# Routing of a mixture of experts in blocks of 32 partitions

### What does this kernel compute?

```python
def _layernorm(x, axis=-1, eps=1e-05):
    m = jnp.mean(x, axis=axis, keepdims=True)
    v = jnp.var(x, axis=axis, keepdims=True)
    return (x - m) / jnp.sqrt(v + eps)
...
    h = jnp.einsum('bnd,ed->bne', x, fc_in_w) + fc_in_b
    alph = jax.nn.sigmoid(alpha_train)[:, None]
    w_eff = w * jnp.clip(d, 0.0, 1.0) @ w.T
    def euler_step(h, _):                       # 8 steps, dt = 1/8, x0 = x
        ax = jnp.einsum('nm,bmd->bnd', adj_mx, h)
        f = alph * 0.5 * (ax - h) + h @ w_eff - h + x0
        return (h + dt * f, None)
...
    logits = tokens @ router_w.T                # 8 experts
    probs = jax.nn.softmax(logits, axis=-1)
    rw, re = jax.lax.top_k(probs, 2)
    rw = rw / jnp.maximum(rw.sum(-1, keepdims=True), 1e-12)
    combine = jnp.zeros((N, E)).at[jnp.arange(N)[:, None], re].set(rw)
    out = tokens
    for e in range(E):
        h = jax.nn.gelu(tokens @ w1[e] + b1[e], approximate=False)
        out = out + combine[:, e:e + 1] * (h @ w2[e] + b2[e])
...
    x = x + gnn(_layernorm(x), adj, ...)        # x is (16, 512, 128), adj (512, 512)
    x = x + ffn(_layernorm(x), ...)
```

### What was edited?

The router's columns become the stationary operand: for each of four quarters (two batch entries, two halves of 256 tokens) a 128x128 weight holds the 16 columns in its own block of 32 and zeros elsewhere, and the transposed tokens move, 256 columns at a time. VectorE transposes the result, and later the gates, in 32x32 blocks. The gates so lie in four quarters of 32 partitions by 256 tokens. The b2 product and the last group's row spreading are done in halves of 256 columns, with weights that are zero outside the quarter. ScalarE makes one copy of the gates in place of two. The gate rows are stored by four transfers in place of two. In the last group's iteration ScalarE's tanh comes behind the copy of the sum. R is 32 and H is 256.

```diff
...
         bias = sb("bias", [P, NT, BABY, D])
         w1s = sb("w1s", [P, 2, E, D], F32R)
         w2s = sb("w2s", [P, 2, E, D], F32R)
-        b2s = sb("b2s", [GB * V, GB, D], F32R)
-        rts = sb("rts", [P, C], F32R)
-        pick = sb("pick", [GB * V, C], F32R)
+        b2s = sb("b2s", [P, GB, 2, D], F32R)
+        rts = sb("rts", [P, 2 * P - R], F32R)
+        quarters = sb("quarters", [P, GB, 2])
+        pick = sb("pick", [P, 2, E], F32R)
         rank_i = sb("rank_i", [P, T, E], I32)
         rank = sb("rank", [P, T, E])
         nhalf = sb("nhalf", [P, T])
...
         zT_next = sb("zT_next", [P, 2, N], F32R)
         rt = sb("rt", [P, 6, T, E])
         rm = sb("rm", [P, 10, T])
-        cc = sb("cc", [P, T, 5, E])
-        combT = sb("combT", [GB * V, N], F32R)
-        comb_out = sb("comb_out", [GB * V, N])
+        lgT = sb("lgT", [P, T, R])
+        cc = sb("cc", [P, T, 4, E])
+        combT = sb("combT", [P, H], F32R)
+        comb_out = sb("comb_out", [P, H])
         work = sb("work", [P, 5, N])
         hid = work[:, 0:2]
         scaled = work[:, 2:5]
...
         yT = sb("yT", [P, N])
         outs = sb("outs", [P, GB, NT, D])
-        b2_raw = yT[0:GB * V, :].rearrange("p (s b c) -> p s b c", s=2, c=D)
-        b2_high = outs[0:GB * V, 0, 0:GB, :]
+        alpha_rows = outs[0:NT, 0, 3, :]
+        rows = outs[0:E + 2 + E, 0, 1, :]
+        b2_raw = yT[:, 0:2 * D].rearrange("p (s c) -> p s c", c=D)
+        b2_high = outs[:, 0, 0, :]
+        b2_top = outs[:, 0, 1, :]
         ident_dt = outs[:, 0, GB, :]
         v2_diag = outs[:, 1]
...
         def q_tile(i):
             return (i // 2) % GB, 2 * (i // 4) + i % 2
+
+        def quarter(b, half):
+
+            return R * (2 * b + half)
         def zt_part(s, b):
...
             load_x(0)
             sp.dma_start(w_raw[:, 1, :], fc_w).then_inc(fc_in, 16)
             sp.wait_ge(b2_zero, 1)
-            for b in range(GB):
-                for k in range(4):
-                    r = b * V + k * E
-                    sp.dma_start(b2_raw[r:r + E, k // 2, b, :], b2).then_inc(b2_in, 16)
+            for r in range(0, P, R):
+                for k in range(3):
+                    sp.dma_start(b2_raw[r + k * E:r + (k + 1) * E, k // 2, :], b2).then_inc(b2_in, 16)
             def replicate(h, k, count, b, e):
...
             def expert_weights(h, g=None):
-                sp.wait_ge(ct_copied, h + 1)
+                sp.wait_ge(comb_ready, h + 1)
                 for b in range(GB):
-                    sp.dma_start(comb_rows[bass.ds(h, 1), b, :, :].rearrange("o e n -> (o e) n"),
-                                 comb_out[b * V + 4 * E:(b + 1) * V, :]).then_inc(comb_stored, 16)
+                    for half in range(2):
+                        last = quarter(b, half) + R
+                        sp.dma_start(comb_rows[bass.ds(h, 1), b, :, half * H:(half + 1) * H].rearrange("o e n -> (o e) n"),
+                                     comb_out[last - E:last, :]).then_inc(comb_stored, 16)
                 if g is not None:
                     sp.wait_ge(q_ready, T * g + T)
                 else:
                     sp.wait_ge(sc_ready, ITEMS * h)
-                sp.wait_ge(comb_stored, 32 * h + 32)
+                sp.wait_ge(comb_stored, 64 * h + 64)
                 if g is not None:
                     replicate(h, 0, 2, 0, 0)
                     replicate(h, 1, 4, 0, 2)
...
             def copy_comb(h):
-                act.wait_ge(ct_mm, h + 1)
-                if not (isinstance(h, int) and h == 0):
-                    act.wait_ge(comb_stored, 32 * h)
-                high(comb_out[:, :], bank[CT_BANK][0:GB * V, :]).then_inc(ct_copied, 1)
-                high(combT[:, :], bank[CT_BANK][0:GB * V, :]).then_inc(ct_high, 1)
+                act.wait_ge(comb_ready, h + 1)
+                high(combT[:, :], comb_out[:, :]).then_inc(ct_high, 1)
             def item_high(h, i):
                 act.wait_ge(sc_ready, ITEMS * h + i + 1)
...
                 item_high(h, ITEMS - 1)
                 if more:
                     high_x0t(g + 1)
-                elif g is not None:
+                copy_sum(h, 1)
+                if g is not None and not more:
                     route_tanh(g)
-                copy_sum(h, 1)
             def iteration(g, first=False, final=False):
                 if not first:
...
                 low_x0t(0, b, X0_SETUP)
             for i in range(3, STEPS):
                 sum_powers(i)
-            v.tensor_copy(pick[:, :], ident[0:GB * V, 0:C])
-            step(v.tensor_copy(rts[:, 0:E], cols[:, RT_COL:RT_COL + E]))
-            low(rts[:, E:C], cols[:, RT_COL:RT_COL + E], rts[:, 0:E])
+            both = ident[:, 0:2 * R].rearrange("p (k r) -> p k r", r=R)
+            v.tensor_tensor(pick[:, :, :], both[:, :, 0:E], both[:, :, E:2 * E], ALU.add)
+            v.tensor_reduce(quarters[:, :, :], ident[:, :].rearrange("p (b h r) -> p b h r", b=GB, r=R), AX.X, ALU.add)
+            first = P - R
+            v.tensor_scalar(rts[:, 0:first], ident[:, 0:first], 0.0, None, ALU.mult)
+            v.tensor_scalar(rts[:, first + C:], ident[:, C:], 0.0, None, ALU.mult)
+            step(v.tensor_copy(rts[:, first:first + E], cols[:, RT_COL:RT_COL + E]))
+            low(rts[:, first + E:first + C], cols[:, RT_COL:RT_COL + E], rts[:, first:first + E])
             for c in range(BABY):
                 dve.wait_ge(fr_mm, c + 1)
...
                 low((w1s, w2s)[k][:, 1], w12_raw[:, k], (w1s, w2s)[k][:, 0])
             def split_b2():
-                dve.wait_ge(b2_in, 16 * 4 * GB)
+                dve.wait_ge(b2_in, 16 * 3 * (P // R))
                 step(v.tensor_copy(b2_high.bitcast(F32R), b2_raw[:, 1]))
                 step(v.tensor_tensor(b2_high, b2_raw[:, 1], b2_high, ALU.subtract))
-                step(v.tensor_copy(b2s[:, :, :], b2_raw[:, 0]))
-                v.tensor_tensor(b2s[:, :, :], b2s[:, :, :].bitcast(FP32), b2_high, ALU.add).then_inc(small_ready, 1)
+                step(v.tensor_copy(b2_top.bitcast(F32R), b2_raw[:, 0]))
+                step(v.tensor_tensor(b2_top, b2_top, b2_high, ALU.add))
+                for b in range(GB):
+                    for half in range(2):
+                        last = v.tensor_scalar(b2s[:, b, half, :], b2_top, quarters[:, b, half:half + 1], None, ALU.mult)
+                last.then_inc(small_ready, 1)
             def per_token(k):
...
             def route_start(h):
                 dve.wait_ge(lg_mm, h + 1)
-                lg = bank[LG_BANK][:, 0:T * C].rearrange("p (t s e) -> p t e s", s=2, e=E)
-                routed(h, 1, v.tensor_reduce(rt[:, 2], lg, AX.X, ALU.add))
-                routed(h, 2, v.tensor_reduce(rm[:, 0, :], rt[:, 2], AX.X, ALU.max))
-                routed(h, 3, v.tensor_tensor(rt[:, 0], rt[:, 2], per_token(0), ALU.subtract))
+                routed(h, 1, v.transpose(lgT[:, :, :].rearrange("p t r -> p (t r)"), bank[LG_BANK][:, 0:H]))
+                lg = lgT[:, :, 0:C].rearrange("p t (s e) -> p t e s", s=2)
+                routed(h, 2, v.tensor_reduce(rt[:, 2], lg, AX.X, ALU.add))
+                routed(h, 3, v.tensor_reduce(rm[:, 0, :], rt[:, 2], AX.X, ALU.max))
+                routed(h, 4, v.tensor_tensor(rt[:, 0], rt[:, 2], per_token(0), ALU.subtract))
             def route_on(h, part):
...
                 else:
-                    routed(h, 14, v.tensor_tensor(rt[:, 4], rt[:, 0], rt[:, 5], ALU.add))
-                    routed(h, 15, v.tensor_copy(cc[:, :, 0:4:2, :].bitcast(F32R), twice(rt[:, 4])))
-                    v.tensor_copy(cc[:, :, 4, :], rt[:, 4])
-                    v.tensor_tensor(cc[:, :, 1:4:2, :], twice(rt[:, 4]), cc[:, :, 0:4:2, :],
-                                    ALU.subtract).then_inc(comb_ready, 1)
+                    routed(h, 15, v.tensor_tensor(cc[:, :, 3, :], rt[:, 0], rt[:, 5], ALU.add))
+                    routed(h, 16, v.tensor_copy(cc[:, :, 0:4:2, :].bitcast(F32R), twice(cc[:, :, 3, :])))
+                    routed(h, 17, v.tensor_tensor(cc[:, :, 1, :], cc[:, :, 3, :], cc[:, :, 0, :], ALU.subtract))
+                    if not (isinstance(h, int) and h == 0):
+                        dve.wait_ge(comb_stored, 64 * h)
+                        dve.wait_ge(ct_high, h)
+                    v.transpose(comb_out[:, :], cc[:, :, :, :].rearrange("p t k e -> p (t k e)")).then_inc(comb_ready, 1)
             def low_z(g, b, banks=ZT_BANK):
                 dve.wait_ge(zt_hi, GB * g + b + 1)
...
             def logits(h):
                 pe.wait_ge(zt_lo, GB * h + GB)
-                for t in range(T):
-                    for s in range(2):
-                        c = slice((t // GB) * P, (t // GB + 1) * P)
-                        last = pe.matmul(bank[LG_BANK][:, t * C:(t + 1) * C], zt_part(s, t % GB)[:, c], rts[:, :],
-                                         start=(s == 0), stop=(s == 1))
+                for b in range(GB):
+                    for half in range(2):
```

(76 more changed lines are left out.)

### What does the profiler show before the change?

The page is one execution under the profiler, slowest core; times in us unless marked ns, Lnnn a source line. Parts: engine busy times, 40 slices in busy tenths (PEclk is TensorE's granted clock), DMA queues, the critical chain, the costliest instruction groups (busy, mean ns, idle before and its releaser), DMA issues.

```text
span 559.7 us, 9276 instructions
## 1 busy us (share of the span) xinstructions
PE 546.2 (98%) x3023; PEld 474.7 (85%) x3023; DVE 433.3 (77%) x1113; ACT 307.2 (55%) x533; POOL 53.5 (10%) x42
## 2 busy tenths in 40 slices
PE   5999999999999999999999999999999999999797
PEld 4778988988899788988899788987899788987585
DVE  6989687689667986689667995689667994489695
ACT  6313433578354863568354873578354872258484
POOL 1102011110110101110110101110110101010100
PEclk9999999999999999999999999999999999999899
DMA  3120010370104400370105500270104400260141
GB/s 125 44 70 1 0 40 1 116 225 1 37 2 178 159 19 19 104 236 0 37 2 164 173 19 19 81 251 8 38 2 155 145 19 21 70 233 1 41 188 39
DMA packets 25759, 43.15 MB, mean 77 GB/s; under 512 B 1462, under 2 KB 20236, under 8 KB 23820
## 3 DMA queue, kind: packets, MB, share of 16 engines
q1 hardware_dynamic: 25740, 42.91, 23.1%
HBM read 38.45 MB, written 4.46 MB: 77 GB/s over the span
## 4 chain that ended last, share of the span: by engine, by line
PE 90%; DVE 5%; issue 1%; ACT 1%; DMA 1%; POOL 0%; SPq 0%
PE bank L967 28%; PE bank L969 27%; PE bank L968 27%; PE bank L1092 2%; DVE scs L544 2%; PE bank L986 1%; PE bank L1112 1%; DVE work L836 1%; PE bank L1106 1%; DMA work<-in_adj_dram 1%; PE bank L995 1%; PE bank L1147 1%; PE bank L1121 1%; PE bank L1099 1%; DVE x L573 0%
## 5 line engine op out<-in xcount | busy, mean ns | idle before, releaser
L478 ACT ACTIVATE work<-bank,cols 128x512 f32<-128x512 f32 x128 | 87.1, 680 | 18.2 <-PE bank L969 18.1
L367 ACT ACTIVATE scs<-work 128x512 fp32r<-128x512 f32 x132 | 83.3, 632 | 25.0 <-DVE work L836 24.1
L544 DVE TENSOR_TENSOR scs<-work,scs 128x512 fp32r<-128x512 f32 x132 | 89.8, 681 | 1.9 <-ACT scs L367 0.5
L967 PE MATMUL bank<-M,GT 128*128 128x384 f32 x192 | 65.7, 342 | 0.0
L969 PE MATMUL bank<-M,GT 128*128 128x384 f32 x192 | 65.0, 339 | 0.0
L968 PE MATMUL bank<-M,GT 128*128 128x384 f32 x192 | 65.0, 338 | 0.0
L836 DVE TENSOR_TENSOR work<-work,GT 128x512 f32<-128x512 f32 x90 | 60.8, 681 | 2.6 <-ACT work L478 2.1
L544 DVE TENSOR_TENSOR GT<-bank,GT 128x512 fp32r<-128x512 f32 x48 | 32.3, 688 | 37.8 <-ACT GT L367 37.5
L367 ACT ACTIVATE GT<-bank 128x512 fp32r<-128x512 f32 x48 | 27.5, 593 | 61.5 <-PE bank L969 59.1
L893 DVE TENSOR_TENSOR Q<-bank,bias 128x384 f32<-128x384 f32 x64 | 35.6, 557 | 32.8 <-PE bank L969 31.9
L337 POOL TENSOR_TENSOR rstd<-ve,nhalf 128x8 f32<-128x8 f32 x16 | 30.6, 1910 | 292.5 <-DVE ve L564 292.5
(11 more groups left out here) (182 smaller groups left out, 1267.8 us busy)
## 6 DMA issues: line engine op xcount, KB each, us to landing
GT<-comb_rows SPq DMA_DIRECT2D x8, 1536.0 KB, 7.1
Q<-comb_rows SPq DMA_DIRECT2D x16, 512.0 KB, 6.1
GT<-comb_rows SPq DMA_DIRECT2D x7, 1024.0 KB, 6.3
xn<-in_x_dram SPq DMA_DIRECT2D x16, 256.0 KB, 7.5
out_dram<-outs SPq DMA_DIRECT2D x16, 256.0 KB, 2.3
GT<-comb_rows SPq DMA_DIRECT2D x7, 512.0 KB, 4.3
work<-in_adj_dram SPq DMA_DIRECT2D x4, 256.0 KB, 3.3
work<-in_L_ffn_w_dram SPq DMA_DIRECT2D x2, 512.0 KB, 6.3
```

Of the source, the lines that this page charges most:

```text
L367: return nc.scalar.activation(dst, src, ACT.Copy)
L478: nc.scalar.activation(hid[:, i % 2, :], bank[UP_BANK[i % 3]][:, :], ACT.Gelu, bias=cols[:, B1_COL + e:B1_COL + e + 1]).then_inc(gelu_done, 1)
L544: return v.tensor_tensor(dst, src, hi.bitcast(FP32), ALU.subtract)
L967: pe.matmul(dst, wh, xh, start=start, stop=False)
```

### How fast was the old version?

| what | value |
|---|---|
| time, median of 3 runs | 561.58 us (561.27 to 563.02) |
| the profiled execution: its own time, its span | 561.54 us, 559.7 us |
| TensorE (PE) busy | 546.2 us, 98% of the span |
| VectorE (DVE) busy | 433.3 us, 77% |
| ScalarE (ACT) busy | 307.2 us, 55% |
| GpSimd (POOL) busy | 53.5 us, 10% |
| mean granted TensorE clock | 0.996 of full speed |
| TensorE idle before the transposes of the output (L1112), for ScalarE's copy | 2.9 us, 2 times |
| TensorE idle before the gate rows of the last group (L1121), for ScalarE's copy | 1.2 us, once |
| all other TensorE idle time listed by the waits | 5.9 us, all before the loop |
| steps between matmuls of 384 columns, 480.09 to 481.86 us (10 steps) | 0.18 us each |

### What did the forecast say?

TensorE, busy 98% of the span and never waiting in the loop, was taken as the bound. 8 x 0.9 less 0.5, plus 7 x 0.43, plus 1.2, is 10.9 us off 561.6: 550.7 us, range 548.0 to 555.5.

### Faster or slower?

New time over old: 0.9824, so faster.

The changed kernel takes 551.96 us (median of 6 runs, 551.33 to 553.18) and the kernel before 562.11 us (560.50 to 563.55, 6 runs). The ratio is 0.9824, with a 95% interval of 0.9802 to 0.9845: 1.8% faster. The two profiled executions have spans of 551.4 us and 559.7 us.

A forecast was written before the change was run, and what follows sets the result against it.

The forecast's parts named there:

- The logits: Eight matmuls of 256 columns replace sixteen on TensorE: 0.90 us a group for 1.81, saving 0.9 us in each of 8.
- The gates' transposes: Four transposes leave TensorE's queue: 0.61 us where one matmul of 0.18 us would stand, saving 0.43 us, counted 7 times.
- VectorE's two block transposes: Added VectorE work, 256 elements a partition each, taken at 0.41 us each from a copy out of PSUM.
- 5 us of room behind the first transpose: In the loop, splits behind the first one are ready about 5 us before TensorE reads them, so transposes have room.
- VectorE's splits: In the last group the last split ends only 0.4 us before TensorE needs it, losing about 0.5 us.
- ScalarE's new order: In the tail, ScalarE copies the sum before the tanh; counted as 1.2 us gained.
- The wait for the copy of the sum: TensorE's wait in the tail, 2.17 us, shrinks by about 1.5 us.
- the wait for the gates: In the tail, TensorE comes earlier to this wait, and the gates' VectorE chain is 0.5 us longer.
- the half clock fell behind the gates: In the tail, an idle TensorE may run slowly behind its wait for the gates; no separate size given.

### Why the prediction came out right, and which terms missed

**The main cause: less time in the queue of an engine that never waits.** TensorE was busy 98% of the span and had no wait inside the loop, as the prediction said. The time from the logits of one group to those of the next, called a period here, is 63.3 us before and 61.9 us after: 1.44 us less in each of the six such periods behind group 1, 8.7 us in all, and 0.8 us more at the last logits. With the old logits put back alone the period was 0.72 us longer, and the kernel 4.2 us slower by the ratios to the kernel before, of 9.9 us that the whole change gave by the same measure; with four TensorE transposes put back where the gates' had stood, the period was 0.43 us longer. The predicted gain was 10.9 us and the measured one, by the medians, 10.2 us. The sum is that close partly by luck, as misses of both signs cancel in it.

**The logits** were to fall from 1.81 to 0.90 us a group, and fell to 1.05, so the term was 0.9 and measured 0.75 us. The prediction took the step of the eight matmuls from a long run of 256-column ones (0.113 us); in place it was 0.12 us, and the first four, which stand behind transposes, took 0.59 us (448.80 to 449.39). The old form took sixteen matmuls with 128 weight columns for 16 moving columns each, at 0.113 us a step (1.81 us for 16), no faster than one with 256 moving columns. That the weights set this step was not tried apart. The Trainium skill, "TensorE: Matmul & The Clock Gate", section "LDWEIGHTS (loading the stationary operand)", has the load cost in ns by the weights' columns, over 1.2; by that, 128 columns are an estimated 107 ns. The 113 ns of the trace agree with it.

**The gates' transposes** were to give 0.43 us a group. Put back by themselves they cost 0.44 us in each of six groups, so the size was right. But the gates' half of the change gave 0.73 us a period, as the large matmuls' steps got shorter too (512 columns: 0.2351 to 0.2297 us), by 0.27 us a group in sum. The prediction had no such term, and why the steps got shorter stays open. By luck this made up for what the logits fell short.

**VectorE's two block transposes** were taken at 0.41 us each, from a copy, and took 0.44 us from PSUM and 0.45 us from SBUF. That they would have room in the loop held from group 2 on: with the logits' one done three times the period stayed at 61.9 us. The slack of the gates' one is thin, though: with both done three times the kernel was 9 us slower, and five of the six periods 0.76 us longer for 0.94 us more VectorE work, through a chain of VectorE's variance, the scaling of x0 and ScalarE's split of y2. The prediction named 5 us of room behind the first transpose and did not look at the second, which has about 0.2 us. The Trainium skill, "VectorE: DVE Perf Modes", section "The three transpose paths", says that VectorE transposes 32x32 blocks only, each by itself; the layout of the whole change is built on that, and for 128x256 values it cost the 0.44 and 0.45 us above.

**Up to the first groups** the prediction had no loss. The profile shows three: 0.5 us for the larger preparation of b2 that makes z late, waits of 0.82 and 0.28 us in group 1, and 1.5 us of half clock at the start. The 0.82 us belong to the logits' new transpose, as VectorE's routing stands there straight ahead of a split that TensorE waits for: the wait is missing with the old logits put back. The half clock need not come with the change: the changed kernel with the old logits put back has the same code up to there, and its products ran at full clock from the first. Whether the change makes it likelier is not shown; it stood in six of the seven changed kernels' profiled executions, in each to 13.4 us or later, and not in the one of the kernel before.

**The last group and the tail.** The prediction took 0.5 us off for VectorE's splits and added 1.2 us for ScalarE's new order, 0.7 us together; the tail, from the end of the last logits to the end of the program, got 1.1 us shorter. The pieces differ more than the sum. TensorE did wait for a split, 0.24 us at 514.17, but the new logits cost the tail 1.4 us in all: with the old ones put back it was 38.4 us and not 39.8. The wait for the copy of the sum shrank by 1.48 us (predicted 1.5), and the wait for the gates rose by 1.42 us, so the waits alone gave nothing. What came earlier is the gates themselves: from the last logits to the first gate row it was 11.2 us before and 9.7 after. There ScalarE's copy stands right behind VectorE, where before four TensorE transposes stood between them, at 528.09, behind matmuls at the half clock. The twelve matmuls that spread the rows also fell from 0.235 to 0.117 us a step at full clock, an estimated 1.4 us, for which the prediction had no term. Against that, the half clock fell behind the gates (522.67 to 526 us), as the prediction feared, where before it lay ahead of them. So the tail's gain came near the forecast by luck in part.

ScalarE's order did matter: with the tanh again ahead of the copy of the sum the profiled tail was 0.9 us longer. The wait for the copy was 2.84 us and not 0.69, the clock fell behind it, and ScalarE, which takes its work in order, copied the gates 2.1 us behind VectorE and not at once. The two kernels' times, 1.4 us apart, have intervals that overlap.

### What carries over to other kernels?

When TensorE's queue is full and never waits, count its steps, not its busy time: here a matmul with 16 moving columns took the same 0.113 us step as one with 256. The product turned round, with the wide side moving, took 1.05 us in place of 1.81 even though most of its weights are zeros. Work moved to an engine that is 77% busy is free only where its queue has slack at that very place; follow what stands behind it through the other engines' queues, as tripling the moved step and reading the first new wait does. In a tail, put first in ScalarE's queue what TensorE waits for, since an idle TensorE may pay again in clock.

### What did the runs show of the hardware?

The clock behind a wait is not certain. Behind a wait of 2.67 us, 1.3 us after its end, the changed kernel had half clock for 3.4 us. The same kernel with four TensorE transposes a group put back waited 2.68 us at the same place, up to 523.82 us, and kept the full clock up to 553 us; its tail was 0.7 us shorter (39.1 against 39.8):

```profile
520.00:527.00 7.00, 5.67 (x22) 4.66 (x23) 6.18 (x11) 4.29 (x9) 2.38 (x1) 0.76 0.27 91
```

```profile
520.00:527.00 7.00, 4.32 (x22) 3.05 (x21) 6.03 (x19) 4.58 (x9) 2.41 (x1) 1.00 0.16 44
...
520.00:553.40 33.40, 26.01 (x119) 19.84 (x118) 25.52 (x49) 21.77 (x37) 2.41 (x1) 1.00 0.29 104
```

The columns are the busy times of the engines, then the granted clock (0.76 and 1.00), the DMA share and the GB/s. The clock at the start varies as well. First products of the changed kernel, and then of the changed kernel with the old logits put back, whose code is the same up to there:

```profile
11.34 0.63 PE L986 MATMUL bank<-LT,scs 128*128 128x512 f32 x1
11.76 0.63 PE L987 MATMUL bank<-LT,scs 128*128 128x512 f32 x1
```

```profile
11.22 0.40 PE L985 MATMUL bank<-LT,scs 128*128 128x512 f32 x1
11.45 0.40 PE L986 MATMUL bank<-LT,scs 128*128 128x512 f32 x1
```

The steps are 0.42 and 0.23 us in these lines, 0.43 and 0.23 us over the run. One profiled pair can so differ by about 1.5 us where the code is the same. Here the profiled spans differ by 8.3 us and the medians by 10.2 us; the half clock at the start is a likely part of that difference, but the executions without a profile do not show their start.
